# A graph network kernel: VectorE widens edge counts by a maximum of a tile with itself instead of a copy

## The chip, the cores and the metric

One core of one Trainium2 chip. The time is device microseconds (us) of a whole execution, median over runs; lower is better. The engines are TensorE (PE, with PEld for its weight loads), VectorE (DVE), ScalarE (ACT), GpSimd (POOL) and SyncE (SP).

## The reference

Three graph convolutions over 12500 nodes and 212500 edges, sorted by target, and then a residual and a layer norm:

```
def conv(h, W, b):
    m = jnp.concatenate([h[dst], h[src], edge_attr], axis=1) @ W + b
    return jax.ops.segment_sum(m, dst, num_segments=n_nodes)
h = jax.nn.relu(conv(x, W1, b1))
h = jax.nn.relu(conv(h, W2, b2))
out = layernorm(x + conv(h, W3, b3))
```

The sum over edges of `h[src]` is the part with the work: for each target node it is a row of edge counts (how many edges come from each source) times the matrix `h`.

## The kernel before

**Batches.** Nodes are taken in 25 batches of 500 targets. `g` counts batches over the three layers: 0 to 24 is layer 0, 25 to 49 layer 1, 50 to 74 layer 2. In layer 0 the counts of each batch are built (TensorE multiplies one-hot masks that VectorE makes, ScalarE writes the counts as fp8e4 into `blocks`) and stored in HBM as `counts`. In layers 1 and 2 they come back in fifths, by SyncE's DMA queue.

**Near and far targets.** The last 125 targets of a batch are "far": for them GpSimd gathers the source rows from HBM by 18 indirect DMAs per batch (line 872, `far_rows`), and TensorE multiplies them with masks (`sum_far`, lines 1661 and 1665), at the end of the batch. `far_rows` has two buffers, so the gathers of batch g + 1 may run while batch g is worked on. `sum_far(g)` waits until all 18 gathers of batch g have landed.

**Split units.** The other 375 targets are multiplied with all 100 tiles of source rows. In layers 1 and 2, some groups of four tiles ("units") are split: `h` is kept there as two fp32r halves, and the counts of the unit, 125 x 1500 in fp8e4, are first widened to fp32r in a ring of three buffers, `spread`. A batch has 15 such units in layer 1 and 25 in layer 2 (there it is all of the work); ScalarE widens those with an even number in the batch (line 1020), VectorE those with an odd number (line 1484). Per batch VectorE thus has 7 units in layer 1 and 12 in layer 2. TensorE uses a unit by four matmuls (line 1615, `apply_split`) and then gives the buffer back (`spread_used`), for which unit u + 3 waits.

**What else VectorE does there.** Once a batch, `make_nodes` takes the result of the convolution from PSUM (line 1366) and, in layer 1, splits it into parts for the next layer (lines 1374 to 1384), in layer 2 adds the residual and makes the layer norm (lines 1388 to 1399), with one widening in between. Nothing else runs on VectorE in layers 1 and 2. The order on each engine is written out by hand: the loops over `g` at the end of each engine's block.

Of the kernel before, what the change touches and what calls it, by code (L numbers as in the profile page):

```python
# [5 lines left out]
def gnn_kernel(nc, x, src, dst, edge_attr, weights, out):  # L6
# [14 lines left out]
    ALU = mybir.AluOpType  # L21
# [7 lines left out]
    L = 125  # L29
    TILES = N // L  # L30
    T = 4
# [9 lines left out]
    DENSE = B - FAR  # L41
# [21 lines left out]
    SPREAD_RING = 3  # L63
# [52 lines left out]
    with ctx:  # L116
# [3 lines left out]
        def sem(name):  # L120
            return ctx.enter_context(nc.semaphore(name))
# [21 lines left out]
        spread = nc.alloc_sbuf_tensor_at("spread", [P, SPREAD_RING, T, WIDE], fp32r, offset=spread_at)  # L143
# [26 lines left out]
        def units_of(g):  # L170

            return SPLIT_OF[g // BATCHES] if BATCHES < g < ALL else 0

        def unit_at(g, i):

            ones_before = BATCHES - 1
            if g < LAST:
                return (g - BATCHES - 1) * FIFTHS * SPLIT_OF[1] + i
            return ones_before * FIFTHS * SPLIT_OF[1] + (g - LAST) * FIFTHS * SPLIT_OF[2] + i
# [11 lines left out]
        def batch_of(g, i):  # L191

            q, r = divmod(i, units_of(g))
            return q * GROUP_OF + r

        def slot_at(n):

            return [BLOCK + k * FIFTH * DENSE for k in range(SLOTS - 1)][n % SLOTS] if n % SLOTS < SLOTS - 1 else 0

        def fifth_of(g, t):  # L200

            return FIFTHS * (g - BATCHES) + t // FIFTH

        def counted(g, t, tiles=1):

            at = slot_at(fifth_of(g, t)) + t % FIFTH * DENSE
            return blocks_flat[0:L, at:at + tiles * DENSE].rearrange("p (t s) -> p t s", t=tiles)
# [155 lines left out]
        dve_spread = sem("dve_spread")  # L363
# [330 lines left out]
        def wait_fifth(engine, g, t):  # L694

            n = fifth_of(g, t)
            engine.wait_ge(block_loaded[n % SLOTS], (n // SLOTS + 1) * DMA)
# [399 lines left out]
        def _(dve):  # L1097
# [260 lines left out]
            def make_nodes(g, amid=None):  # L1358
# [31 lines left out]
                if amid:  # L1390
                    spread_dve(g + 1, amid, amid + 2)
# [81 lines left out]
            def spread_dve(g, first, stop):  # L1473

                for i in range(first + 1 - first % 2, min(stop, FIFTHS * units_of(g)), 2):
                    u = unit_at(g, i)
                    t = batch_of(g, i) * T
                    if i == 1 or batch_of(g, i - 2) // GROUP_OF != t // FIFTH:
                        wait_fifth(dve, g, t)
                    if u >= SPREAD_RING:  # L1480
                        dve.wait_ge(spread_used, u - SPREAD_RING + 1)
                    else:
                        dve.wait_ge(spread_cleared, 1)
                    nc.vector.tensor_copy(spread[0:L, u % SPREAD_RING, :, 0:DENSE], counted(g, t, T)).then_inc(dve_spread, 1)  # L1484

            def halve(q):

# [23 lines left out]
            for q in range(FIFTHS):  # L1511
                halve(q)
            spread_dve(BATCHES + 1, 0, 2)
            for g in range(BATCHES, ALL):

                h = g + 1
                m = units_of(h)
                if g % BATCHES == 0:
                    spread_dve(h, 3, 2 * m + 2)
                    if g == BATCHES:  # L1520
                        find_bad()
                    spread_dve(h, 2 * m + 2, FIFTHS * m)
                    spread_dve(h + 1, 0, 2)
                    make_nodes(g)
                    continue
                nodes_at = 7 if h % BATCHES == 0 else 3 * m + 2 + m % 2
                spread_dve(h, 3, nodes_at)
                if LAST < g and h < ALL:
                    make_nodes(g, nodes_at)
                    spread_dve(h, nodes_at + 2, FIFTHS * m)  # L1530
                else:
                    make_nodes(g)
                    spread_dve(h, nodes_at, FIFTHS * m)
                spread_dve(h + 1, 0, 2)
# [287 lines left out]
```

## Time and profile before

| what | value |
|---|---|
| median of 3 runs | 2756.28 us (2754.69 to 2756.95) |
| profiled execution | 2756.52 us, its span 2754.7 us, so 1.8 us lie around the span |
| busy share: PE, PEld, DVE, ACT, POOL | 92%, 63%, 70%, 73%, 61% |
| mean granted TensorE clock | 0.981 of full speed |

Busy time leaves out waiting, semaphores and the issuing of DMAs. The share of a whole span mixes three layers with different limits, so each layer has to be read by itself. A gather's row on GpSimd is the time in which GpSimd makes the transfer's descriptors, not the transfer.

### The profile page before, as it was taken

To read this page: it belongs to the slowest core of one execution; us is meant where nothing else is said; L and a number is where in the kernel's file an instruction comes from. 1 tells how busy PE (TensorE), PEld (TensorE's weight loads), DVE (VectorE), ACT (ScalarE), POOL (GpSimd) and SP (SyncE) were. 2 spreads that over 40 slices of the span, in tenths; PEclk is the share of its full clock that TensorE was granted. 3 is DMA by queue.
4 is the path that set the end of the run, shared out by engine and by line. 5 is a ranking of instruction groups with operands and counts; after the bars stand their busy time and mean duration, and the time that the engine had idled before them with its cause. 6 is when DMAs were issued, how large, how long until landed. Compare 5 with 4: busy or idle time off the path is not lost.

```text
span 2754.7 us, 53486 instructions
## 1 busy us (share of the span) xinstructions
PE 2532.0 (92%) x19203; PEld 1738.7 (63%) x19203; DVE 1916.2 (70%) x4349; ACT 2010.2 (73%) x2852; POOL 1671.1 (61%) x1391
## 2 busy tenths in 40 slices
PE   1599999999999999999999999999997888888887
PEld 0155555555555555555566777777776777777776
DVE  6999999999999999999853333333333555555554
ACT  5699899899899899899614555555556777777776
POOL 5345455454445345345347777777757877777776
PEclk9699999999999999999999999999998999999999
DMA  4443443443533533533557777777775777777774
GB/s 96 109 164 114 157 154 114 174 135 115 183 126 117 185 118 120 189 114 119 204 178 272 252 262 252 258 257 251 261 248 193 242 240 233 243 240 247 239 235 128
DMA packets 257350, 519.43 MB, mean 189 GB/s; under 512 B 153954, under 2 KB 189784, under 8 KB 253889
## 3 DMA queue, kind: packets, MB, share of 16 engines
q1 hardware_dynamic: 152596, 299.50, 33.0%
q10 hardware_dynamic: 57404, 146.14, 14.1%
q0 software_dynamic: 47088, 70.34, 9.5%
q8 instruction: 160, 2.62, 0.4%
q14 instruction: 102, 0.83, 0.1%
HBM read 361.98 MB, written 153.81 MB: 187 GB/s over the span
## 4 chain that ended last, share of the span: by engine, by line
PE 71%; POOL 16%; issue 5%; DVE 3%; ACT 3%; DMA 1%; ACTq 0%; SPq 0%; POOLq 0%; DVEq 0%
PE ps L1600 20%; POOL far_rows L872 16%; PE ps L1571 14%; PE ps L1615 12%; PE ps L1629 12%; PE ps L1648 3%; PE ps L1700 3%; PE ps L1661 2%; PE ps L1701 2%; ACT spread L1020 2%; PE ps L1665 1%; PE ps L1686 1%; ACT blocks L955 1%; PE ps L1675 1%; DVE is_key L1243 0%
## 5 line engine op out<-in xcount | busy, mean ns | idle before, releaser
L872 POOL DMA_INDIRECT far_rows<-parts,far_src x1350 | 1618.0, 1198 | 1036.6 <-issue 418.6
L955 ACT ACTIVATE blocks<-ps 128x505 fp8e4<-128x505 f32 x1875 | 1116.5, 756 | 128.8 <-PE ps L1571 126.2
L1020 ACT CAST spread<-blocks 125x1500 fp32r<-125x1500 fp8e4 x517 | 735.5, 1443 | 351.1 <-PE ps L1615 316.4
L1600 PE MATMUL ps<-blocks,parts 125*128 125x375 fp8e4 x3560 | 937.2, 325 | 4.1 <-ACT blocks L955 2.4
L1484 DVE CAST spread<-blocks 125x1500 fp32r<-125x1500 fp8e4 x468 | 449.5, 961 | 674.2 <-PE ps L1615 671.1
L1571 PE MATMUL ps<-is_key,is_low 128*128 128x505 bf16 x1875 | 702.2, 385 | 29.9 <-DMA w_own<-in_L_gnn_W 13.3
L1243 DVE TENSOR_SCALAR is_key<-from_one,parts 128x500 bf16<-128x500 f16 x1875 | 604.5, 353 | 1.8 <-PE ps L1571 1.0
L1615 PE MATMUL ps<-spread,halves_last 125*128 125x376 f32 x2500 | 500.9, 348 | 88.0 <-ACT spread L1020 83.7
L1615 PEld LDWEIGHTS ps<-spread,halves_last 125*128 125x128 f32 x2500 | 424.4, 191 | 138.6 <-ACT spread L1020 125.7
L1600 PEld LDWEIGHTS ps<-blocks,parts 125*128 125x128 bf16 x3560 | 321.0, 99 | 258.9 <-issue 45.2
L1629 PE MATMUL ps<-blocks,parts 125*64 125x375 fp8e4 x3560 | 356.7, 329 | 0.0
L1571 PEld LDWEIGHTS ps<-is_key,is_low 128*128 128x128 bf16 x1875 | 185.2, 100 | 214.0 <-DVE is_key L1243 29.1
L1233 DVE TENSOR_TENSOR is_low<-from_one,parts 128x640 bf16<-128x640 f16 x375 | 305.4, 814 | 9.8 <-PE ps L1571 6.8
L1629 PEld LDWEIGHTS ps<-blocks,parts 125*64 125x64 bf16 x3560 | 171.8, 109 | 177.3 <-issue 131.0
L1615 PE MATMUL ps<-spread,halves_kept 125*128 125x376 f32 x960 | 231.5, 363 | 3.7 <-DVE spread L1484 3.7
L1615 PEld LDWEIGHTS ps<-spread,halves_kept 125*128 125x128 f32 x960 | 161.3, 190 | 20.8 <-issue 7.4
L1278 DVE SCALAR_TENSOR_TENSOR masks<-dst_stage,from_one 128x825 bf16<-128x825 int32 x125 | 125.8, 1006 | 0.0
L1700 PE MATMUL ps<-w_src,acc_sb 128*125 128x64 f32 x600 | 119.1, 280 | 1.3 <-ACT own_sb L1031 1.3
L1615 PE MATMUL ps<-spread,halves_third 125*128 125x376 f32 x480 | 118.5, 368 | 0.1
L1701 PE MATMUL ps<-w_own,own_sb 113*125 113x64 f32 x600 | 114.5, 273 | 0.0
L1661 PE MATMUL ps<-far_masks,far_rows 128*128 128x125 fp8e4 x1350 | 92.3, 222 | 22.5 <-DMA far_rows<-parts,far_src 22.4
L1700 PEld LDWEIGHTS ps<-w_src,acc_sb 128*125 128x125 f32 x600 | 91.6, 187 | 33.6 <-issue 29.1
(146 smaller groups left out, 1557.4 us busy)
## 6 DMA issues: line engine op xcount, KB each, us to landing
blocks<-counts SPq DMA_DIRECT2D x250, 937.5 KB
counts<-blocks ACTq DMA_DIRECT2D x25, 4687.5 KB
far_rows<-parts,far_src POOLq DMA_INDIRECT x1350
far_masks<-far_masks_kept SPq DMA_DIRECT2D x50, 281.2 KB, 3.0
attr_stage<-in_edge_attr SPq DMA_DIRECT2D x125, 88.0 KB
far_masks_kept<-far_masks SPq DMA_DIRECT2D x25, 281.2 KB, 12.4
h_rows<-rows ACTq DMA_DIRECT2D x49, 128.0 KB
own_sb<-attr_sums ACTq DMA_DIRECT2D x49, 95.7 KB
```

The lines of the kernel that those rows point to most:

```text
L872: nc.gpsimd.indirect_dma_start(far_rows[:, g % 2, j, :], None, parts_d[layer], bass.IndirectOffsetOnAxis(ap=far_src[:, g % BATCHES, j:j + ...
L955: nc.scalar.activation(blocks[:, b % 2, :, n * W:(n + 1) * W], build[:, c % BUILD, 0:COLS].rearrange("p (t w) -> p t w", w=W), ACT.Copy, s ...
L1020: nc.scalar.copy(spread[0:L, u % SPREAD_RING, :, 0:DENSE], counted(g, t, T)).then_inc(act_spread, 1)
L1233: nc.vector.tensor_tensor(is_low[:, m % 2, :, :], from_one[:, 0:P].rearrange("p (a l) -> p a l", a=1).to_broadcast([P, LOWS, P]), lows[:, ...
L1243: nc.vector.tensor_scalar(is_key[:, c % KEY_RING, 0:KEYS], from_one[:, :], keys[:, b, n:n + 1], None, ALU.is_equal).then_inc(keyed, 1)
L1484: nc.vector.tensor_copy(spread[0:L, u % SPREAD_RING, :, 0:DENSE], counted(g, t, T)).then_inc(dve_spread, 1)
L1571: nc.tensor.matmul(build[:, c % BUILD, 0:COLS], is_low[:, c // LOWS % 2, c % LOWS, :], is_key[:, c % KEY_RING, 0:COLS], start=True, stop=T ...
L1600: nc.tensor.matmul(acc_ps(g), parts[0:L, layer % 2, whole_tile(layer, t), 0:2, :].rearrange("p k d -> p (k d)"), moving, start=alone, stop ...
L1615: last = nc.tensor.matmul(acc_ps(g, slice(0, WIDE)), rows[:, j, :, :].rearrange("p k d -> p (k d)"), spread[0:L, u % SPREAD_RING, j, :], s ...
L1629: last = nc.tensor.matmul(acc_ps(g)[side:side + D, :], parts[0:L, layer % 2, whole_tile(layer, t), 2, :], moving, start=False, stop=(t >= ...
L1700: nc.tensor.matmul(z_ps[:, t, :], acc_flat[:, at], w_src[layer][:, :], start=True, stop=False)
L1701: last = nc.tensor.matmul(z_ps[:, t, :], own_sb[:, g % 2, at], w_own[layer][:, :], start=False, stop=True)
```

## The change

One instruction changes, at line 1484 in `spread_dve`. Where VectorE widened a unit by a copy with a cast from fp8e4 to fp32r, it now takes the elementwise maximum of the same counts with themselves, a two-operand operation with the same output. There are 468 of them, and their place in VectorE's order is as before; no other engine's instructions change.

```
-                    nc.vector.tensor_copy(spread[0:L, u % SPREAD_RING, :, 0:DENSE], counted(g, t, T)).then_inc(dve_spread, 1)
+                    nc.vector.tensor_tensor(spread[0:L, u % SPREAD_RING, :, 0:DENSE], counted(g, t, T), counted(g, t, T), ALU.max
+                                            ).then_inc(dve_spread, 1)
```

## Rows read from the trace of the kernel before

**Rows 1.** The page's costliest groups: busy, mean ns, then idle before and releaser.
```profile
L872 POOL DMA_INDIRECT far_rows<-parts,far_src x1350 | 1618.0, 1198 | 1036.6 <-issue 418.6
L1484 DVE CAST spread<-blocks 125x1500 fp32r<-125x1500 fp8e4 x468 | 449.5, 961 | 674.2 <-PE ps L1615 671.1
```

**Rows 2.** Busy time by stage: layer 1 and layer 2, between sums of far edges.
```profile
core 0: us, PE busy (x) PEld busy (x) DVE busy (x) ACT busy (x) POOL busy (x), PEclk, DMA share, GB/s
1442.68:2054.07 611.39, 607.44 (x4645) 436.71 (x4645) 217.57 (x333) 324.40 (x334) 475.05 (x427) 0.99 0.77 257
2098.83:2744.10 645.27, 548.49 (x3702) 492.04 (x3702) 341.08 (x474) 461.00 (x378) 511.09 (x429) 0.98 0.70 233
```

**Rows 3.** TensorE's timeline, `sum_far`: start, duration, instruction [idle before and releaser].
```profile
1770.84 1.20 PE L1661 MATMUL ps<-far_masks,far_rows 128*128 128x125 fp8e4 x18
...
2419.81 1.20 PE L1661 MATMUL ps<-far_masks,far_rows 128*128 128x125 fp8e4 x18
2446.22 1.18 PE L1661 MATMUL ps<-far_masks,far_rows 128*128 128x125 fp8e4 x18
2473.31 1.19 PE L1661 MATMUL ps<-far_masks,far_rows 128*128 128x125 fp8e4 x18 [0.58 <-DMA far_rows<-parts,far_src]
```

**Rows 4.** GpSimd's timeline: two gathers with no widening beside them.
```profile
2093.09 0.94 POOL L872 DMA_INDIRECT far_rows<-parts,far_src  x1 [0.30 <-issue]
2094.34 0.94 POOL L872 DMA_INDIRECT far_rows<-parts,far_src  x1 [0.30 <-issue]
```

**Rows 5.** Timeline of layer 1: three gathers, two casts.
```profile
1747.54 1.57 POOL L872 DMA_INDIRECT far_rows<-parts,far_src  x1 [0.30 <-issue]
1748.06 0.94 DVE L1484 CAST spread<-blocks 125x1500 fp32r<-125x1500 fp8e4 x1 [4.13 <-PE ps L1615]
...
1764.82 1.30 POOL L872 DMA_INDIRECT far_rows<-parts,far_src  x1 [0.30 <-issue]
...
1768.57 0.94 DVE L1484 CAST spread<-blocks 125x1500 fp32r<-125x1500 fp8e4 x1 [2.58 <-PE ps L1615]
1768.92 1.41 POOL L872 DMA_INDIRECT far_rows<-parts,far_src  x1 [0.30 <-issue]
```

**Rows 6.** Timeline of layer 0: gathers beside VectorE's two-operand operations.
```profile
164.80 0.94 POOL L872 DMA_INDIRECT far_rows<-parts,far_src  x1 [0.30 <-issue]
165.12 0.93 DVE L1293 SCALAR_TENSOR_TENSOR far_masks<-far_dst,from_one 128x750 fp8e4<-128x750 int32 x1
...
250.37 1.01 DVE L1278 SCALAR_TENSOR_TENSOR masks<-dst_stage,from_one 128x825 bf16<-128x825 int32 x1
250.43 1.77 POOL L872 DMA_INDIRECT far_rows<-parts,far_src  x1 [2.36 <-PE ps L1686]
```

**Rows 7.** Timeline of layer 2: a tile times itself, and a gather.
```profile
2439.59 0.42 DVE L1394 TENSOR_TENSOR left<-z 125x256 f32<-125x256 f32 x1
2439.65 1.18 POOL L872 DMA_INDIRECT far_rows<-parts,far_src  x1 [0.31 <-issue]
```

**Rows 8.** Groups by line and shape: two two-operand operations on fp32.
```profile
L1394 DVE TENSOR_TENSOR left<-z 125x256 f32<-125x256 f32 x25 | 10.6, 425 | 0.9
...
L1211 DVE TENSOR_TENSOR parts<-parts 125x6400 f32<-125x6400 f32 x1 | 6.8, 6817 | 0.0
```

**Rows 9.** VectorE's timeline, one batch of layer 2: six of its twelve casts.
```profile
2476.03 0.94 DVE L1484 CAST spread<-blocks 125x1500 fp32r<-125x1500 fp8e4 x1 [3.35 <-PE ps L1615]
...
2479.20 0.94 DVE L1484 CAST spread<-blocks 125x1500 fp32r<-125x1500 fp8e4 x1 [0.79 <-PE ps L1615]
2482.62 0.94 DVE L1484 CAST spread<-blocks 125x1500 fp32r<-125x1500 fp8e4 x1 [2.48 <-PE ps L1615]
...
2491.73 1.00 DVE L1484 CAST spread<-blocks 125x1500 fp32r<-125x1500 fp8e4 x1
...
2494.89 0.93 DVE L1484 CAST spread<-blocks 125x1500 fp32r<-125x1500 fp8e4 x1
...
2498.80 0.94 DVE L1484 CAST spread<-blocks 125x1500 fp32r<-125x1500 fp8e4 x1 [1.18 <-PE ps L1615]
```

## Prediction

> **What bounds the kernel now.** I read the stages first, then the queues inside a stage, then pairs of neighbouring rows on two engines. The change touches layers 1 and 2 only, and the two behave differently [rows 2]. In layer 1 TensorE is busy for 607.44 of 611.39 us: it is the bound, 25.47 us a batch (611.39 over 24 batches). In layer 2 it is busy for 548.49 of 645.27 us, 26.89 us a batch, so something else holds it. VectorE is busy for a third of layer 1 and half of layer 2, and its casts wait 671 us for TensorE to give a buffer back [rows 1]. By busy shares VectorE has room for a longer operation.
>
> The queue that the shares hide is GpSimd's. A gather alone takes 0.94 us and the next one starts 0.30 us behind it, 1.245 us from start to start [rows 4]. Eighteen make 22.4 us a batch. But the mean gather takes 1.20 us, not 0.94 [rows 1], and idle time ahead of it is the same 0.30 us wherever a batch is shown: GpSimd runs without a pause and needs 25 to 27 us for a batch, about as long as the batch takes. In layer 2 the sum of far edges therefore waits for the last gather in many batches (0.58 us in the one shown); where it does not wait the batch takes 26.41 us (2419.81 to 2446.22) [rows 3]. In layer 1 the last gather of a batch ends at 1766.12 (1764.82 + 1.30) [rows 5] and its sum starts at 1770.84 [rows 3], 4.7 us later. Part of that is the transfer's landing, so the slack lies between 0 and 4.7 us; I take 3, and it can be used up once, not per batch.
>
> Why do gathers take longer than 0.94? The pairs show it [rows 5]. A gather that starts while a VectorE cast runs ends 0.82 us after the cast: cast to 1769.51, gather from 1768.92 to 1770.33. A gather in whose first half a cast starts ends 0.12 us after it: cast to 1749.00, gather to 1749.11. So a widening holds GpSimd back, and GpSimd has next to nothing to spare. That is the place to price.
>
> **The new operation alone.** No row has a two-operand operation of this shape. On fp32, 256 elements take 425 ns and 6400 take 6817 ns [rows 8], so 1.040 ns an element, and 1500 elements take 425 + 1244 x 1.040 = 1719 ns, against a mean of 961 ns for the cast [rows 1]. The bounds are 961 (the smaller input lets it run at the cast's rate) and 1719 ns; I take 1.72 us, because every two-operand row here with a 4-byte side has that slope. The increase is 0.76 us, 468 x 0.76 = 356 us of VectorE time.
>
> The Trainium skill (VectorE: DVE Perf Modes, "The perf-mode tier table") has the copy in a doubled mode and `tensor_tensor` on fp32 at one element a cycle. By its 0.96 GHz and some 150 cycles ahead the estimate would be 1.72 us as well.
>
> **What it does to a buffer of the ring.** A buffer's successive users are units u, u + 3, u + 6, by turns ScalarE and VectorE, so one round of six units holds one VectorE operation. If nothing else is late, 0.76 us per six units is 25 / 6 x 0.76 = 3.2 us a batch in layer 2, from 26.4 to 29.6 us; the idle time of VectorE can't cover this, as it is the wait for that very round. In layer 1 TensorE has other matmuls between units, and the casts wait up to 4 us for a buffer [rows 5]: I cost it at nothing there; with that cover gone it would be 15 / 6 x 0.76 = 1.9 us a batch.
>
> **What it does to GpSimd.** Does a two-operand operation hold gathers back as a cast does? Layer 0 has both cases [rows 6]. The one at 250.37 was running when the gather at 250.43 started; the gather ended at 252.20, 0.82 us after it (251.38). The one at 165.12 started 0.32 us into a gather, and that gather took its plain 0.94 us. In layer 2 a tile multiplied with itself, so with one tile for both operands, did the first as well: it ended at 2440.01, the gather at 2440.83 [rows 7]. So one in progress at a gather's start delays it to 0.82 us after its own end; one that starts later leaves that gather alone and, being longer than 1.245 us, always meets the next start.
>
> The loss to one such operation is its end minus the gather's start, less 0.12. The start falls 0 to 1.245 us after the operation's start, so the loss is 1.72 - 0.12 - (0 to 1.245) = 0.35 to 1.60 us, in the middle 0.97. A batch now loses about 3 us in layer 1 and 4.5 in layer 2 (25.5 and 26.9 less 22.4), some 0.4 per cast.
>
> Layer 1: seven operations a batch, far apart (seven spacings in 25.6 us, the batch before starts the same pattern), so I take the middle: 7 x 0.97 = 6.8, and 0.2 for the short two-operand operations of the node part. 22.4 + 6.8 + 0.2 = 29.4 us a batch, over TensorE's 25.47: GpSimd becomes the bound. 24 x 3.9 = 94, less the 3 us of slack: **+91 us**.
>
> Layer 2: twelve a batch, close together, so I walk one batch [rows 9]. From 2476.03 to 2498.80 there are eleven spacings, 22.77 us. Five of them are shorter than 1.79 (the new operation and 0.07 to start it); they sum to 7.79 and must grow to 8.95, so the stretch takes 23.93. In each spacing one gather gets through, held to the end of the operation; in the two long ones (2479.20 to 2482.62, 2491.73 to 2494.89) two. Thirteen gathers alone take 16.2, so 7.7 are lost, and 0.97 to the twelfth operation, ahead of the sum: 8.7. With 0.5 for the short operations a batch takes 22.4 + 8.7 + 0.5 = 31.6 us. This is above the 29.6 of the ring, so GpSimd sets it. 24 x (31.6 - 26.89) = **+113 us**.
>
> The profiled execution took 2756.5 us with what lies around its span, within the runs' 2754.7 to 2757.0. 2756.5 + 91 + 113 = **2960 us**. With 0.8 to 1.1 us per operation in layer 1 and 0.6 to 0.97 in layer 2 this case gives 2895 to 3055 us.
>
> **The rivals.** *The gathers go free.* If the new operation does not hold GpSimd, its batch falls to 22.4 us. Layer 1 stays, and layer 2 is set by the ring: 24 x (29.6 - 26.89) = 65, 2821 us. For it speaks the gather at 164.80; against it those at 250.43 and 2439.65.
>
> The Trainium skill (SBUF — State Buffer, "Who interferes with whom") has this rule: a VectorE operation with two SBUF inputs contends with GpSimd's reads, not with its writes, and `tensor_tensor` is named as one that did not stall descriptors made by GpSimd. The rows agree for the later part of a gather and disagree for its start.
>
> *Faster.* As above, and the 0.76 us is swallowed by the ring because units meet their matmuls late anyway: layer 2 then falls from 26.89 to the 26.4 us of a batch without a gather wait, 24 x 0.5 = 12 us, 2744 us. It decides if gathers lose under 0.3 us per operation and the ring less than 0.1 us per six units. VectorE's 671 us of idle time speak for it, that they are waits for a buffer against it.
>
> *Held to the end at any time.* If it holds a gather in its second part too, as a cast does, each loss grows by the whole 0.76: 468 x 0.76 - 3 = 353, 3110 us. The gather at 164.80 speaks against it; that VectorE will run such long operations nearly back to back, which no row has, speaks for it.
>
> *It doesn't do what it says.* At the cast's rate with the cast's hold, 2756 us.
>
> **Chances.** Forecast 0.64, held at any time 0.15, gathers free 0.12, faster 0.05, no change 0.04. The range has to take in most of the first three: 2815 to 3130 us. About 0.2% is what a measurement of this kernel can tell; faster by more 0.05, within it 0.05, slower 0.90.
>
> **What would show it.** VectorE at line 1484: 1.72 us each. Gathers: mean from 1.20 to about 1.33 us in layer 1 and 1.46 in layer 2 (a batch less 18 x 0.30, over 18), those that start inside the operation ending 0.82 us after it, those with one starting later at 0.94. The sum of far edges waiting for gathers, some 4 us a batch in layer 1, where it now waits for nothing. Batches of 29.4 and 31.6 us, layer 0 unchanged. I am wrong if gathers stay at or below 1.20 us, or if the sums wait for nothing and TensorE waits for VectorE's units instead.

## The result and the profile after

| what | before | after |
|---|---|---|
| median of 8 runs each | 2756.04 us | 2948.33 us (2945.54 to 2951.26) |
| span of the profiled execution | 2754.7 us | 2950.0 us |
| layer 1, a batch | 25.47 us | 28.73 us |
| layer 2, a batch | 26.94 us | 31.61 us |
| last sum of layer 1 to first of layer 2 | 43.44 us | 46.94 us |

The ratio is 1.0699 (95% interval 1.0687 to 1.0710), 192 us slower; 2960 was forecast. A batch is counted here and below from the start of one sum of far edges to the next, in the mean over 24 batches (in layer 2 of before this gives 26.94; the stretch of [rows 2] gives 26.89). The first of the 24 is shorter than the rest and the second longer (27.5 and 33.5 us in layer 2 after); the 22 behind them take 31.71 us in the mean there, and 28.89 in layer 1. The three differences make 24 x 3.26 + 24 x 4.67 + 3.5 = 194 of the 195 us by which the span grew.

The page's groups after, for the two lines of [rows 1], and the shares of the chain that ended last:

```profile
PE 44%; POOL 42%; issue 10%; DVE 3%; ACT 1%; DMA 1%; POOLq 0%; SPq 0%; ACTq 0%; DVEq 0%
...
L872 POOL DMA_INDIRECT far_rows<-parts,far_src x1350 | 1811.6, 1342 | 1038.9 <-issue 417.7
L1484 DVE TENSOR_TENSOR spread<-blocks 125x1500 fp32r<-125x1500 fp8e4 x468 | 798.7, 1720 | 540.0 <-PE ps L1616 533.5
```

VectorE still shows 540 us of idle time ahead of its operation. A table of busy shares would not name GpSimd: it is busy for 63% of the span. The chain does: GpSimd's share of it is 42%. Of before the same line of the page, with 16%, reads:

```profile
PE 71%; POOL 16%; issue 5%; DVE 3%; ACT 3%; DMA 1%; ACTq 0%; SPq 0%; POOLq 0%; DVEq 0%
```

Busy time by stage after, layer 1 and layer 2 (the stages of [rows 2]):

```profile
core 0: us, PE busy (x) PEld busy (x) DVE busy (x) ACT busy (x) POOL busy (x), PEclk, DMA share, GB/s
1442.04:2131.61 689.57, 623.95 (x4647) 449.21 (x4645) 342.10 (x335) 324.39 (x334) 556.92 (x429) 0.97 0.68 228
2178.55:2937.14 758.59, 598.50 (x3700) 527.93 (x3701) 548.37 (x474) 466.34 (x378) 625.97 (x431) 0.92 0.60 198
```

In layer 1 GpSimd's 556.92 us and the 0.30 us ahead of each of 429 gathers make 688 of 689.57 us, and in layer 2 it is 757 of 758.59 us. In layer 1 TensorE, busy for all but 4 us before, now stands still for 66 us. The waits say for whom (engine, what it waited for: us in all, times, longest), in layer 1 after:

```profile
POOL far_rows L872 <- issue: 130.7, 429, 0.3
...
PE ps L1662 <- DMA far_rows<-parts,far_src: 65.5, 24, 7.1
```

That is 2.7 us in each of 24 batches, and before it was 3.9 us in one. One stretch shows how a gather is lengthened. First GpSimd, then VectorE, in layer 1 after:

```profile
1847.09 1.76 POOL L872 DMA_INDIRECT far_rows<-parts,far_src  x1 [0.30 <-issue]
1849.15 2.07 POOL L872 DMA_INDIRECT far_rows<-parts,far_src  x1 [0.30 <-issue]
1851.53 0.94 POOL L872 DMA_INDIRECT far_rows<-parts,far_src  x1 [0.30 <-issue]
1852.78 2.04 POOL L872 DMA_INDIRECT far_rows<-parts,far_src  x1 [0.30 <-issue]
...
1856.38 0.94 POOL L872 DMA_INDIRECT far_rows<-parts,far_src  x1 [0.30 <-issue]
```

```profile
1846.31 1.72 DVE L1484 TENSOR_TENSOR spread<-blocks 125x1500 fp32r<-125x1500 fp8e4 x1 [7.82 <-PE ps L1616]
1848.69 1.72 DVE L1484 TENSOR_TENSOR spread<-blocks 125x1500 fp32r<-125x1500 fp8e4 x1 [0.66 <-PE ps L1616]
1852.28 1.72 DVE L1484 TENSOR_TENSOR spread<-blocks 125x1500 fp32r<-125x1500 fp8e4 x1 [1.87 <-PE ps L1616]
...
1856.48 1.72 DVE L1484 TENSOR_TENSOR spread<-blocks 125x1500 fp32r<-125x1500 fp8e4 x1 [2.48 <-PE ps L1616]
```

The gather at 1847.09 starts under an operation that ends at 1848.03 and ends itself at 1848.85, 0.82 us later. The next starts at 1849.15 under one that ends at 1850.41, and ends at 1851.22, 0.81 us later. The third is at work when the operation of 1852.28 starts, and takes its plain 0.94 us. The fourth starts under that same operation and ends 0.82 us after it. The last has an operation start only 0.10 us into it and takes 0.94 us too; so do all 79 gathers of the two layers that start under no such operation and have one start in their first 0.5 us. A cast is different there: in layers 1 and 2 of before, a gather that has a cast start up to 0.51 us into it ends 0.12 us after the cast, and only a cast that starts 0.52 us or more into it does not lengthen it.

At the end of a batch the sum is waiting. Layer 1 after, GpSimd's last gather of a batch with the first of the next, then TensorE:

```profile
1839.61 0.94 POOL L872 DMA_INDIRECT far_rows<-parts,far_src  x1 [0.30 <-issue]
1840.86 0.94 POOL L872 DMA_INDIRECT far_rows<-parts,far_src  x1 [0.30 <-issue]
```

```profile
1842.26 1.30 PE L1662 MATMUL ps<-far_masks,far_rows 128*128 128x125 fp8e4 x18 [3.15 <-DMA far_rows<-parts,far_src]
1871.41 1.19 PE L1662 MATMUL ps<-far_masks,far_rows 128*128 128x125 fp8e4 x18 [2.00 <-DMA far_rows<-parts,far_src]
```

The last gather ends at 1840.55 and the sum starts at 1842.26, 1.7 us later (the transfer's landing). It is 1.6 to 2.1 us in the batches looked at in both layers, so after the change GpSimd sets both.

### The profile page after: what moved, and what is told of

It is laid out like the page before. It is cut to its first block, busy times and chain, and to the rows that moved or that the text cites. A ratio compares the mean times of both kernels' runs of the same rounds, so it can differ in the third digit from the quotient of the medians.

```text
span 2950.0 us, 53486 instructions
## 1 busy us (share of the span) xinstructions
PE 2599.6 (88%) x19203; PEld 1786.2 (61%) x19203; DVE 2260.8 (77%) x4349; ACT 2016.5 (68%) x2852; POOL 1864.0 (63%) x1391
## 3 DMA queue, kind: packets, MB, share of 16 engines
q1 hardware_dynamic: 152596, 299.50, 30.8%
## 4 chain that ended last, share of the span: by engine, by line
PE 44%; POOL 42%; issue 10%; DVE 3%; ACT 1%; DMA 1%; POOLq 0%; SPq 0%; ACTq 0%; DVEq 0%
POOL far_rows L872 41%; PE ps L1601 14%; PE ps L1572 13%; PE ps L1630 8%; PE ps L1649 3%; PE ps L1701 1%; PE ps L1662 1%; PE ps L1676 1%; PE ps L1702 1%; ACT blocks L955 1%; PE ps L1666 1%; PE ps L1687 1%; DVE is_key L1243 0%; DMA far_rows<-parts,far_src 0%; DMA far_rows<-in_dst 0%
## 5 line engine op out<-in xcount | busy, mean ns | idle before, releaser
L872 POOL DMA_INDIRECT far_rows<-parts,far_src x1350 | 1811.6, 1342 | 1038.9 <-issue 417.7
L1484 DVE TENSOR_TENSOR spread<-blocks 125x1500 fp32r<-125x1500 fp8e4 x468 | 798.7, 1720 | 540.0 <-PE ps L1616 533.5
L1616 PE MATMUL ps<-spread,halves_last 125*128 125x376 f32 x2500 | 550.0, 368 | 134.7 <-ACT spread L1020 82.0
L1616 PEld LDWEIGHTS ps<-spread,halves_last 125*128 125x128 f32 x2500 | 458.6, 206 | 200.0 <-ACT spread L1020 106.2
L1616 PE MATMUL ps<-spread,halves_kept 125*128 125x376 f32 x960 | 240.0, 373 | 4.5 <-DVE spread L1484 4.5
L1616 PEld LDWEIGHTS ps<-spread,halves_kept 125*128 125x128 f32 x960 | 168.7, 198 | 23.1 <-issue 10.3
L1662 PEld LDWEIGHTS ps<-far_masks,far_rows 128*128 128x128 bf16 x1350 | 81.4, 100 | 120.2 <-issue 117.6
L1026 ACT COPY acc_sb<-ps 128x500 f32<-128x500 f32 x50 | 28.9, 578 | 150.7 <-PE ps L1666 147.0
```

The costliest lines, as they stand in the source:

```text
L872: nc.gpsimd.indirect_dma_start(far_rows[:, g % 2, j, :], None, parts_d[layer], bass.IndirectOffsetOnAxis(ap=far_src[:, g % BATCHES, j:j + ...
L1484: nc.vector.tensor_tensor(spread[0:L, u % SPREAD_RING, :, 0:DENSE], counted(g, t, T), counted(g, t, T), ALU.max).then_inc(dve_spread, 1)
L1616: last = nc.tensor.matmul(acc_ps(g, slice(0, WIDE)), rows[:, j, :, :].rearrange("p k d -> p (k d)"), spread[0:L, u % SPREAD_RING, j, :], s ...
L1662: nc.tensor.matmul(acc_ps(g, at), far_rows[:, g % 2, j, 0:2 * D], far_masks[:, g % 2, j, :], start=(j == 0), stop=False)
```

## The experiments

Two theories were set against each other. *The hold*: the operation has two operands in SBUF, and while it runs no gather gets past its start, so GpSimd sets the batch. *The long operation*: 0.76 us more on VectorE and in the ring of three buffers is the cost, and the lengthened gathers only go along with it. What they gave, with before and after beside them (layers in us a batch, gathers in us):

| run | time, us | layer 1 | layer 2 | mean gather, layers 1 and 2 |
|---|---|---|---|---|
| before | 2756.0 | 25.47 | 26.94 | 1.11, 1.19 |
| after | 2948.3 | 28.73 | 31.61 | 1.30, 1.45 |
| e1: second operand in PSUM | 2834.8 | 25.44 | 30.35 | 0.96, 0.96 |
| e4: maximum with an immediate | 2757.9 | 25.47 | 26.97 | 1.11, 1.19 |
| e5: after, half the gathers | 2832.7 | 25.31 | 30.31 | 1.42, 1.50 |
| e6: before, half the gathers | 2732.9 | 25.32 | 26.33 | 1.10, 1.19 |
| e2: change in layer 1 only | 2835.7 | 28.73 | 26.99 | 1.30, 1.19 |
| e3: change in layer 2 only | 2870.9 | 25.59 | 31.48 | 1.11, 1.45 |
| e7: three PSUM operations a batch | 2748.1 | 25.47 | 26.41 | 1.11, 1.15 |
| e8: e1 with four buffers | 2768.9 | 25.43 | 27.75 | 0.96, 0.96 |
| e10: before with four buffers | 2795.7 | 25.50 | 28.54 | 1.11, 1.28 |
| e11: after with four buffers | 2895.1 | 28.83 | 29.43 | 1.31, 1.33 |
| e9: six PSUM operations, four buffers | 2738.3 | 25.47 | 26.33 | 1.11, 1.10 |
| e12: e1, unit 19 by a cast | 2828.7 | 25.34 | 30.13 | 0.96, 0.97 |

**e1: one operand in PSUM.** The maximum is taken with a column of zeros in PSUM, cleared once; counts are not negative, so it is the same result.

```
-    nc.vector.tensor_tensor(spread[...], counted(g, t, T), counted(g, t, T), ALU.max)
+    nc.vector.tensor_tensor(spread[...], counted(g, t, T),
+                            ps[0:L, 1, 0:1].rearrange("p (t a) -> p t a", a=1).to_broadcast([L, T, DENSE]), ALU.max)
```

> The maximum is taken with a zero in PSUM (one column, broadcast) instead of with the counts themselves: still two operands and one element at a time, but only one operand in SBUF. Theory H (a two-operand operation with both operands in SBUF holds a gather that starts under it): the operation still takes 1.7 to 1.8 us, gathers under it take 0.94 us, the mean gather falls to about 1.0 us, layer 1 is back at 25.5 us a batch, layer 2 is set by the ring of three buffers at about 29.6, in all about 2821 us (2795 to 2840). Theory R (the time comes from the longer operation, in the ring and on VectorE): about 2948 us as with the change.

Measured: 2834.75 us, ratio 1.0285 (1.0268 to 1.0302). The operation is as long as after (the group of its line over the whole span of e1, then the gathers of layer 2):

```profile
L1484 DVE TENSOR_TENSOR spread<-blocks,ps 125x1500 fp32r<-125x1500 fp8e4 x468 | 796.3, 1715 | 424.4 <-PE ps L1618 417.0 <-issue 0.3
```

```profile
L872 POOL DMA_INDIRECT far_rows<-parts,far_src x429 | 409.7, 955 | 282.8 <-PE ps L1668 158.1 <-issue 124.7
```

GpSimd's timeline in layer 2 of e1, and under it VectorE's:

```profile
2492.57 0.94 POOL L872 DMA_INDIRECT far_rows<-parts,far_src  x1 [0.30 <-issue]
2493.82 0.94 POOL L872 DMA_INDIRECT far_rows<-parts,far_src  x1 [0.30 <-issue]
2495.07 0.94 POOL L872 DMA_INDIRECT far_rows<-parts,far_src  x1 [0.30 <-issue]
```

```profile
2492.59 3.34 DVE L1484 TENSOR_TENSOR spread<-blocks,ps 125x1500 fp32r<-125x1500 fp8e4 x2 [1.70 <-PE ps L1618]
```

Gathers start in the middle of an operation of the same length and take 0.94 us. GpSimd now waits for TensorE to free `far_rows` (158 us), the reverse of after. So the hold belongs to the two SBUF operands and not to the duration. Reading one tile twice, as the change does, is not needed for it: in e1 a short sum of two different SBUF tiles (line 1388, `z` and the rows of `x`) still holds a gather that starts under it. VectorE, then GpSimd:

```profile
2318.11 0.42 DVE L1388 TENSOR_TENSOR z<-z,is_key 125x256 f32<-125x256 f32 x1
```

```profile
2318.22 1.12 POOL L872 DMA_INDIRECT far_rows<-parts,far_src  x1 [0.31 <-issue]
```

This gather ends at 2319.34, 0.81 us after that operation. Layer 1 is back at 25.44 us: all of its loss was the hold. Layer 2 is not: 30.35 us a batch are left, of 31.61 after and 26.94 before.

The Trainium skill (SBUF — State Buffer, "Who interferes with whom") has that a VectorE instruction with at most one SBUF input, outside the two-port modes, does not contend with GpSimd. e1 agrees, with gathers of 0.955 us.

**e4: the same maximum with a number.** `tensor_scalar(..., counted(g, t, T), 0.0, None, ALU.max)`.

> The maximum is taken with the constant 0 instead of with the counts themselves: one tensor operand. Theory H: 0.94 us each, the cast's hold on gathers, 2756 us as before the change. Rival M (the maximum itself is slow, however many operands it has): 1.72 us each and about 2948 us.

Measured: 2757.89 us, ratio 1.0006 (0.9996 to 1.0015), no difference. The group of its line:

```profile
L1484 DVE TENSOR_SCALAR spread<-blocks 125x1500 fp32r<-125x1500 fp8e4 x468 | 451.7, 966 | 673.1 <-PE ps L1615 669.8
```

A maximum with a number costs what the cast costs, and its gathers take what they take under casts, so the second tensor is the cause of the 1.72 us, and with e1 its place in SBUF is the cause of the longer hold.

**e5 and e6: half the gathers.** In layers 1 and 2 nine instead of eighteen gathers are issued a batch (and the sum waits for nine; half of the far rows are left out), in the changed kernel (e5) and in the one before (e6).

```
-    for j in range(FJ):
+    for j in range(FJ // 2):
```

> The changed kernel with 9 instead of 18 gathers a batch in layers 1 and 2 (half of the far rows are left out there). Theory H: GpSimd needs about 11.2 us a batch plus some 10 us of holds and is no longer the bound; layer 1 at 25.5 us a batch, layer 2 at the ring's 29.6, about 2821 us (2795 to 2840), the same as with the operand in PSUM. Theory R: no change from 2948 us, as VectorE's work is the same.

> The kernel before with 9 instead of 18 gathers a batch in layers 1 and 2 (half of the far rows are left out there). Theory H: layer 1 unchanged, layer 2 from 26.9 to about 26.4 us a batch, 2744 us (2735 to 2750). Rival (the gathers were hidden in the kernel before): 2756 us.

Measured: e5 2832.74 us, ratio 1.0281 (1.0264 to 1.0298), and e6 2732.86, 0.9918 (0.9902 to 0.9935). With GpSimd relieved in another way, the changed kernel falls to 2 us under what e1 gave, though the gathers that are left are held (1.42 and 1.50 us). So it is GpSimd's time and no other trait of e1. e6 says that the gathers already cost 23 us before the change. That is more than was expected of it (2735 us at the least): layer 2 came to 26.33 us as foreseen, but layer 1 and the stretch between the layers gave some 4 us each as well.

**e2 and e3: one layer each.** The condition `g < LAST` or `g >= LAST` picks the maximum, otherwise the cast.

> The maximum in layer 1 only, the cast in layer 2. Theory H: gathers bind layer 1 at 28.7 us a batch instead of 25.5, layer 2 stays at 26.9: 2756 + 24 x 3.25 = 2834 us (2825 to 2842). Theory R (the ring of buffers and VectorE's longer operation are all of it): TensorE's other matmuls cover the longer operation in layer 1, 2756 us.

> The maximum in layer 2 only, the cast in layer 1. Both theories put layer 2 at 31.6 us a batch; with layer 1 at 25.5 that is 2756 + 24 x 4.7 = 2869 us, and some 3 more for the first batch of layer 2 (2862 to 2878). If the two parts did not add up, one layer would hide work of the other, which neither theory has.

Measured: e2 2835.65 us, ratio 1.0289 (1.0273 to 1.0305); e3 2870.9, 1.0421 (1.0405 to 1.0437). They add 79 and 115 us, 194 together against 192 for both: the layers hardly interact. Forecast were 91 and 113, so layer 1's share was put too high.

**e7: a mixture.** In layer 2 units 1, 7 and 15 use the operation of e1, all others the cast.

> The cast as before, but in layer 2 units 1, 7 and 15 of a batch, whose buffers are ready over 1.2 us ahead of their matmuls, are widened by the maximum with a zero in PSUM. Theory H: each of the three spares GpSimd a hold of about 0.37 us, a batch of gathers falls from 26.9 to 25.8 us, and layer 2 comes to the ring's 26.3 to 26.5: about 2744 us (2738 to 2752), 0.4% below the kernel before. Theory R: three longer operations cost something or nothing, 2756 to 2790 us.

Measured: 2748.07 us (2740.57 to 2749.37), ratio 0.9970 (0.9958 to 0.9983), 0.3% faster than before. In the profiled execution the gathers of layer 2 fall from 1.19 to 1.15 us and the batch to 26.41, the length of the batch without a wait for gathers in [rows 3]. That execution was the fastest of the six (2740.57 us; the others took 2745 to 2749), so the trace shows more gain than the median has.

**e8, e10, e11: a fourth buffer in layer 2.** It lies where `halves_third`, used in layer 1 alone, was. e8 has the operation of e1, e10 the cast, e11 the changed operation.

```
+    def spread_of(u):
+        k = u % SPREAD_RING if u < FIRST else (u - FIRST) % (SPREAD_RING + 1)
+        return spread[0:L, k, :, :] if k < SPREAD_RING else spread_more[0:L, :, :]
...
-    dve.wait_ge(spread_used, u - SPREAD_RING + 1)
+    dve.wait_ge(spread_used, free_after(u))
```

> The maximum with a zero in PSUM everywhere, and in layer 2 a ring of four buffers instead of three. With four, a buffer's users are all of one engine, and a round of it holds four units. If the 30.35 us a batch of layer 2 in the run with the operand in PSUM is the price of the ring, it falls to VectorE's own work, about 12 x 1.8 + 4.4 = 26 to 27.5 us a batch: 2834.75 - 24 x 3.3 = about 2755 us (2740 to 2785). If it is something else (gathers after all, or ScalarE), it stays near 2835 us.

> The kernel before with four buffers in layer 2. Theory H: layer 2 was bound by gathers at 26.9 us a batch for most batches, so more buffers give little: 2745 to 2757 us. Theory R (the ring sets layer 2 of the kernel before): about 24.5 to 25.5 us a batch, 2705 to 2725 us.

> The changed kernel with four buffers in layer 2. Theory H: GpSimd, held by the maximum, sets layer 2 whatever the ring does: 30.5 to 32 us a batch, 2920 to 2955 us. Theory R: layer 2 falls by the ring's share, to 27 us a batch or less, at most about 2840 us.

Measured: e8 2768.9 us, ratio 1.0041 (1.0026 to 1.0055); e10 2795.68, 1.0140 (1.0123 to 1.0157); e11 2895.07, 1.0493 (1.0476 to 1.0511). e8 is 66 us under e1, 62 of them in layer 2 (24 x 2.6): of the 82 us that e1 had lost there against before, most came from the ring. e10 and e11 came out as neither theory had it. GpSimd's gathers in layer 2 of before, e10, after and e11, in this order, one fence each:

```profile
L872 POOL DMA_INDIRECT far_rows<-parts,far_src x431 | 513.7, 1192 | 131.3 <-issue 131.3
```

```profile
L885 POOL DMA_INDIRECT far_rows<-parts,far_src x431 | 552.4, 1282 | 131.4 <-issue 131.4
```

```profile
L872 POOL DMA_INDIRECT far_rows<-parts,far_src x431 | 626.0, 1452 | 131.4 <-issue 131.4
```

```profile
L885 POOL DMA_INDIRECT far_rows<-parts,far_src x431 | 573.9, 1331 | 131.3 <-issue 131.3
```

In all four GpSimd never pauses, so the batch is 18 x (mean + 0.30). From before to e10 that is 18 x 0.09 = 1.6 us more, the whole of 28.54 - 26.94; from after to e11 18 x 0.12 = 2.2 us less, the whole of 31.61 - 29.43. A fourth buffer moves the widenings in time, and where they fall against the gathers' starts decides. For e10 its trace shows how. VectorE's casts in layer 2 start at least 1.36 us apart in before; with four buffers some follow each other more closely, and a gather that has waited for one cast is caught by the next. GpSimd, then VectorE, in e10:

```profile
2192.91 2.04 POOL L885 DMA_INDIRECT far_rows<-parts,far_src  x1 [0.31 <-issue]
```

```profile
2192.60 0.94 DVE L1499 CAST spread_more<-blocks 125x1500 fp32r<-125x1500 fp8e4 x1 [1.37 <-PE ps L1630]
2193.89 0.94 DVE L1499 CAST spread<-blocks 125x1500 fp32r<-125x1500 fp8e4 x1 [0.35 <-PE ps L1630]
```

The gather starts under the first cast, the second starts 0.35 us after the end of the first, and the gather ends at 2194.95, 0.12 us after the second. Such gathers are 55 of 431 in layer 2 of e10 (1.95 us in the mean) and none in before. For e11 the spacing is argued from the sums alone.

**e9: both means together.** Four buffers in layer 2, where units 1, 5, 9, ... use the operation of e1 (six of the twelve) and the others the cast.

> A version meant to beat both: four buffers in layer 2, and there every other unit of VectorE (six of twelve a batch) by the maximum with a zero in PSUM, the rest by the cast. Theory H: gathers 22.4 + 0.5 + 6 x 0.37 = 25.1 us a batch, VectorE 6 x 0.96 + 6 x 1.75 + 4.4 = 20.7, so 25 to 26 us a batch in layer 2: 2715 to 2740 us. If either gathers or the ring were no bound, it would not be below the kernel with four buffers alone.

Measured: 2738.28 us (2736.13 to 2739.61), ratio 0.9931 (0.9914 to 0.9947), the fastest of the kernels that do all of the work, 18 us under the kernel before. Gathers in layer 2 take 1.10 us, the batch 26.33 (25 to 26 were expected).

**e12: the node part's unit.** e1 in layer 2 takes 30.35 us a batch and the forecast's ring term gave 29.6. VectorE's unit 19 lies in the middle of `make_nodes`; ScalarE waits for the variance behind it. e12 makes it a cast again.

```
+    if g >= LAST and i == 19:
+        nc.vector.tensor_copy(...)
```

> The maximum against the zero column in PSUM, as in the earlier run of that form (2834.75 us, layer 2 at 30.35 us a batch, gathers free), but the one unit of each layer-2 batch that VectorE casts in the middle of the node part (unit 19) is a plain cast again; 11 of 12 operations stay long. Open is why layer 2 took 30.35 us a batch and not the 29.6 of the ring term. Theory N (node part): the long unit 19 keeps the variance, ScalarE's root and the ScalarE units queued behind it waiting, TensorE stands still and then runs at a lower granted clock (spread matmuls 370 ns, against 347 before). Then a batch falls to 29.3 (29.6 less a twelfth of 3.2), about 2811 us (2806 to 2817), the root's idle time falls from 77 to about 45 us, spread matmuls fall to 345 to 356 ns and the clock of layer 2 rises to 0.95 or more. Rival R (every long operation costs the ring the same, 3.9 us over 12): a batch falls by 0.33 to 30.0, about 2827 us (2822 to 2833), and the matmuls and the clock stay near 370 ns and 0.92.

Measured: 2828.65 us, ratio 1.0263 (1.0246 to 1.0280). The total is the rival's, but not its reason: the clock of layer 2 is 0.90 of full speed, under the 0.92 that it has in e1. The root's wait did fall, though not to the 45 us of theory N (groups over the whole span, in before, e1 and e12):

```profile
L1036 ACT ACTIVATE std<-var,eps 125x4 f32<-125x4 f32 x25 | 7.4, 297 | 44.0 <-DVE var L1395 44.0
```

```profile
L1036 ACT ACTIVATE std<-var,eps 125x4 f32<-125x4 f32 x25 | 7.4, 297 | 76.9 <-DVE var L1395 76.9
```

```profile
L1036 ACT ACTIVATE std<-var,eps 125x4 f32<-125x4 f32 x25 | 7.4, 297 | 61.7 <-DVE var L1395 61.7
```

And its batches come in two kinds. Whole batches of e12 by the clock, one of the early ones and one of the later:

```profile
core 0: us, PE busy (x) PEld busy (x) DVE busy (x) ACT busy (x) POOL busy (x), PEclk, DMA share, GB/s
2201.87:2231.48 29.61, 24.65 (x158) 21.74 (x157) 22.29 (x21) 19.92 (x17) 17.49 (x18) 0.94 0.69 222
2291.95:2322.65 30.70, 25.76 (x157) 23.17 (x157) 22.59 (x21) 19.85 (x16) 17.49 (x18) 0.89 0.64 211
```

Three batches, from 2172.36 to 2261.26, take 29.5 to 29.8 us, near the 29.3 of theory N. The 18 behind them take 30.6 to 30.8, as long as those of e1 (30.4 and 31.0 by turns); the mean of 30.13 lies lower because the first of the layer takes 19.7 us. Between the two kinds the number of instructions is the same; TensorE is busy for 1.11 us longer, and the batch is 1.09 us longer. Single microseconds of the longer one, at its end, then of the shorter one:

```profile
2315.00:2316.00 1.00, 0.00 (x0) 0.00 (x0) 0.95 (x3) 1.00 (x1) 0.69 (x2) 0.81 0.95 155
2316.00:2317.00 1.00, 0.63 (x2) 0.63 (x3) 1.00 (x1) 1.00 (x2) 0.71 (x1) 0.50 0.77 300
...
2321.00:2322.00 1.00, 1.00 (x5) 1.00 (x4) 0.14 (x1) 0.85 (x1) 0.00 (x0) 0.50 0.56 127
```

```profile
2225.00:2226.00 1.00, 0.00 (x0) 0.00 (x0) 0.97 (x3) 1.00 (x1) 0.70 (x2) 1.00 0.74 107
...
2229.00:2230.00 1.00, 1.00 (x5) 1.00 (x5) 0.20 (x1) 1.00 (x1) 0.00 (x0) 0.50 0.16 32
2230.00:2231.00 1.00, 1.00 (x7) 1.00 (x6) 0.00 (x0) 0.56 (x2) 0.00 (x0) 0.86 0.57 109
```

In both, TensorE stands still in the node part and the clock drops behind that from 2.4 to 1.2 GHz (0.50). In the longer batch it is at 1.2 GHz in all six slices from 2316 to 2322, in the shorter in three (2227 to 2230). The whole of layer 2, in e1 and under it in e12, says what the two sides come to:

```profile
2092.22:2820.74 728.52, 596.20 (x3702) 529.74 (x3701) 547.96 (x475) 466.57 (x378) 409.05 (x429) 0.92 0.63 206
```

```profile
2090.88:2814.06 723.18, 606.08 (x3702) 542.29 (x3701) 532.00 (x475) 467.16 (x378) 416.22 (x428) 0.90 0.64 208
```

TensorE stands still for 117.1 us where it was 132.3, 0.63 us a batch less and about twice R's 0.33; and it is busy for 9.9 us more. So theory N names a real cost, but at the lower clock two thirds of what the shorter unit gave were lost again. That R's total came out is a coincidence of the two. By the clock in the traces, the two lengths of stay at 1.2 GHz are in e1 as well, by turns from the third batch on, with few exceptions; in e12 the longer one stands in every batch behind the first but those three. Why that is so stays open.

## Why the prediction was right, and where it was not

**The bound.** Right. GpSimd's queue sets both layers after the change, and it had next to nothing to spare before (e6: 23 us).

**The operation.** 1720 ns measured against 1719 from the slope of [rows 8]. e4 adds that the type of the output is no cause, only the second tensor is.

**The rule of the hold.** Right in both halves, 0.82 us after the operation's end for a gather that starts under it, nothing for one that is at work, however early in it the operation starts. It was read from rows of other operations [rows 6, 7], and it holds for this one. e1 and e5 show that this is the cause of the loss in layer 1, and not just a companion.

**Layer 1.** The loss per operation was sized at 0.97 us. 18 gathers lengthened from 0.943 to 1.301 make 6.4 us, less 0.05 for the short operations (by the gathers that end 0.82 us after one; 0.2 was forecast), over 7: 0.91. A batch takes 28.73 and not 29.4 us, and the layer costs 78 us (e2: 79) and not 91. This is most of the 12 us by which 2960 was too high. The sums' waiting, put at 4 us a batch, was 2.7: the batch grew by 3.26 where 3.9 were forecast, and TensorE was also busy for 0.7 us a batch more ((623.95 - 607.44) / 24).

**Layer 2.** 31.61 us against 31.6 from the walk along one batch: 24 x 4.67 = 112 against 113. The mechanism is the walk's, but that it hit the hundredth is luck, as its spacing was wrong. Of the twelve operations of a batch in layer 2 after, the first three (one row) and the last:

```profile
2368.59 5.16 DVE L1484 TENSOR_TENSOR spread<-blocks 125x1500 fp32r<-125x1500 fp8e4 x3 [3.52 <-PE ps L1616]
...
2395.49 1.72 DVE L1484 TENSOR_TENSOR spread<-blocks 125x1500 fp32r<-125x1500 fp8e4 x1 [1.85 <-PE ps L1616]
```

The stretch from the first start to the last is 26.9 us and not 23.93. The walk widened the five shortest spacings to 1.79 us; they are 1.64 or 1.81 us, and four of the six that it had left alone grew by 0.5 us or more. An operation cost the gathers 0.78 us in the mean, where the walk had (7.7 + 0.97) / 12 = 0.72, and the short operations, put at 0.5 us a batch, cost nothing. The two errors cancel. Not foreseen were the 3.5 us between the layers.

**The ring.** This term was mis-sized: 29.6 us forecast, 30.35 measured when it is alone (e1; 30.31 in e5), and 30.70 in the 22 batches behind the first two of e1. It did not decide the total only because GpSimd's 31.6 lies above it. The slope of 0.76 us per six units took no account of TensorE, whose matmuls on the widened units became longer. In layer 2 of before and of e1:

```profile
L1615 PE MATMUL ps<-spread,halves_last 125*128 125x376 f32 x2360 | 472.1, 347 | 82.2 <-ACT spread L1020 80.3 <-issue 1.7
```

```profile
L1618 PE MATMUL ps<-spread,halves_last 125*128 125x376 f32 x2361 | 522.2, 370 | 129.2 <-ACT spread L1020 81.1 <-DVE spread L1484 47.8
```

That is 50 us over 24 batches, 2.1 us a batch, at a granted clock of 0.92 of full speed and not 0.98. Layer 2 of before as a whole, to set beside the row of e1 (under e12):

```profile
2095.70:2742.28 646.58, 549.80 (x3701) 493.18 (x3701) 341.08 (x474) 461.00 (x378) 513.61 (x431) 0.98 0.70 232
```

Layer 2 of e1 is longer by 81.9 us. TensorE is busy for 46.4 of them, 1.9 us a batch, and stands still for 35.5, 1.5 us a batch. The forecast had the whole of the ring's term as waiting. How long the ring alone would make a batch at full clock can't be told from these runs, as no run has a layer 2 of long operations at full clock.

**The two prices are not added.** Layer 2 has two bounds close together. Without the hold it takes 30.35 us (e1), with a wider ring and the hold 29.43 (e11), with neither 27.75 (e8), with both 31.61. Taking away the hold alone gains only 1.26 us, widening the ring alone 2.18, both 3.86. A ring of four has its own before, though, 28.54 us (e10), as it also moves the casts. Beside that the change costs 0.89 us a batch in layer 2 (e11), and the long operation without the hold gains 0.79 (e8).

**The rivals.** *Gathers go free* was wrong about the gathers; made free by e1, the kernel takes 2835, where the rival's sum gave 2821, too low mainly by the ring's term. *Held at any time* falls by the gather at 1856.38, where a cast starting as early would have held it; the one at 1851.53 does not decide it, as 0.75 us into a gather a cast holds nothing either. *Faster* falls by e1 already: even with free gathers the long operation costs 78 us. *It doesn't do what it says* falls by the 1720 ns.

## What to carry to other kernels

Before a VectorE operation gets a second SBUF operand, look at what GpSimd issues beside it: by the gaps between gathers, not by its busy share, see whether it has anything to spare. If the second operand is a constant, an immediate costs nothing (e4), and one in PSUM leaves GpSimd alone at the price of the longer operation (e1). Where gathers are the bound, a few such operations among the casts can pay (0.3% in e7, 0.7% in e9), and a wider ring by itself may not (e10).

## What the runs showed of the hardware that was not expected

- A fourth buffer made the kernel before slower by 1.4%, with no instruction of the gathers changed: mean gather in layer 2 from 1.19 to 1.28 us, as casts that follow each other closely hold the same gather twice (e10).
- An operation that takes 0.76 us longer than a cast can leave GpSimd more time than the cast does: mean gather 0.955 us under the maximum with PSUM, 1.192 under casts. In e9 six of them per batch make the kernel faster.
- TensorE's clock fell to 1.2 GHz behind the node part in batches where it stood still there, and batches with the same instructions took 29.6 us where three of the single microseconds looked at are at 1.2 GHz, and 30.7 us where six are (e12).
